# Projections that wait for each pair of input slices, and use eight PSUM banks

**Profile.** One profiled execution on the slowest core, in us unless ns is written; L12 is line 12 of the kernel. 1 busy time (PEld: TensorE's weight loads), 2 busy tenths in 40 slices (PEclk: granted clock), 3 DMA queues, 4 the chain that ended last, 5 costly groups with the idle time before them and its releaser, 6 DMA issues.

```text
span 4107.0 us, 51849 instructions; the slowest of 8 cores (4087.2 to 4107.0 us)
## 1 busy us (share of the span) xinstructions
PE 3252.4 (79%) x19808; PEld 2134.2 (52%) x19808; DVE 1658.6 (40%) x3600; ACT 1368.7 (33%) x2176; POOL 112.2 (3%) x215
## 2 busy tenths in 40 slices
PE   0028988979888888989888898888879888888984
PEld 0016655555555555556555555555555555555552
DVE  2314345261634526163452507254360725336162
ACT  3443233242423323242332314242241424234141
POOL 1100000000000000000000000000000000000000
PEclk6567989999898998989898698989889899988987
DMA  6773331413133241313314141422314142231413
GB/s 208 255 259 122 124 144 72 174 62 155 72 128 139 81 166 62 152 75 124 144 74 173 62 167 60 164 103 93 154 62 167 60 164 103 104 143 62 173 43 133
DMA packets 54162, 511.25 MB, mean 124 GB/s; under 512 B 5792, under 2 KB 5920, under 8 KB 28576
## 3 DMA queue, kind: packets, MB, share of 16 engines
q0 software_dynamic: 30384, 266.35, 16.2%
q1 hardware_dynamic: 23536, 241.58, 16.1%
HBM read 465.97 MB, written 41.94 MB: 124 GB/s over the span
## 4 chain that ended last, share of the span: by engine, by line
PE 62%; DVE 23%; issue 6%; DMA 4%; ACT 4%; DVEq 1%; POOL 0%; ACTq 0%; SPq 0%; POOLq 0%
PE pb L508 34%; PE pb L456 13%; PE pb L659 5%; DVE attn_sb L690 5%; DVE stats L687 5%; PE pb L759 4%; DVE ao_sb L797 2%; PE pb L649 2%; DMA wsc<-pl 2%; PE pb L721 2%; PE pb L401 1%; DVE attnT_sb L732 1%; DVE fml L424 1%; DVE sc L831 1%; DVE x_sb L847 1%
## 5 line engine op out<-in xcount | busy, mean ns | idle before, releaser
L687 DVE TENSOR_REDUCE stats<-pb 128x1 f32<-128x384 f32 (+2 forms) x512 | 269.6, 527 | 882.8 <-PE pb L659 882.8
L759 PE MATMUL pb<-v_sb,attnT_sb 128*128 128x64 f32 x2880 | 476.0, 308 | 84.7 <-DVE attnT_sb L732 83.3
L759 PEld LDWEIGHTS pb<-v_sb,attnT_sb 128*128 128x128 f32 x2880 | 434.3, 224 | 160.4 <-issue 157.5
L701 ACT ACT_TABLE_LOAD x256 | 328.4, 1283 | 524.8 <-DVE attn_sb L690 524.5
L456 PE MATMUL pb<-fmh,slot0h 128*128 128x256 bf16 x1024 | 279.8, 273 | 262.6 <-DMA slot0l<-wsc 262.6
L456 PE MATMUL pb<-fmh,slot1h 128*128 128x256 bf16 x960 | 283.6, 295 | 149.9 <-DVE sc L831 86.9
L508 PE MATMUL pb<-slot2h,fmh 128*128 128x512 bf16 x992 | 375.9, 379 | 13.4 <-ACT ao_sb L888 13.4
L508 PE MATMUL pb<-slot2h,fml 128*128 128x512 bf16 x992 | 375.9, 379 | 0.0
L508 PE MATMUL pb<-slot2l,fmh 128*128 128x512 bf16 x992 | 375.9, 379 | 0.0
L690 DVE TENSOR_SCALAR attn_sb<-pb,stats 128x384 f32<-128x384 f32 (+2 forms) x512 | 303.7, 593 | 56.4 <-DVE stats L687 1.8
L414 ACT ACT_TABLE_LOAD x32 | 41.1, 1283 | 841.1 <-PE pb L401 841.1
(11 more groups left out here) (114 smaller groups left out, 4819.5 us busy)
## 6 DMA issues: line engine op xcount, KB each, us to landing
slot0h<-wsc SPq DMA_DIRECT2D x33, 2048.0 KB, 10.7
slot1h<-wsc SPq DMA_DIRECT2D x33, 2048.0 KB, 10.9
slot0l<-wsc POOLq DMA_DIRECT2D x33, 2048.0 KB, 12.8
slot1l<-wsc POOLq DMA_DIRECT2D x33, 2048.0 KB, 13.0
slot2h<-wsc SPq DMA_DIRECT2D x33, 2048.0 KB, 10.7
slot2l<-wsc POOLq DMA_DIRECT2D x33, 2048.0 KB, 13.2
x_sb<-x POOLq DMA_DIRECT2D x32, 512.0 KB, 6.1
y<-sc POOLq DMA_DIRECT2D x32, 512.0 KB, 3.8
```

Of the source, the lines that this page charges most:

```text
L687: ev[f"mx_{g}_{uu}"] = ve.inc(vector.reduce_max(stats[:, P + up:P + up + 1], kept, axis=AX.X))
L701: ev[f"ex_{g}_{uu}"] = ac.inc(scalar.activation(attn_sb[:, up * SL:up * SL + (c1 - c0 + 1) * 128], attn_sb[:, up * SL:up * SL + (c1 - c0 + ...
L759: ins = tensor.matmul(pb[b_av][:, (h % 8) * DH:(h % 8 + 1) * DH], lhsT, rhs, start=(first_in_bank and ci == 0), stop=(last_in_bank and ci ...
```

**Starting point.**

- time, median of 3 runs: 4374.19 us (4211.11 to 4448.85)
- the profiled execution's own time: 4108.54 us
- its span on the slowest core: 4107.0 us
- spans of the 8 cores: 4087.2 to 4107.0 us
- TensorE matmul busy: 3252.4 us (79%)
- VectorE busy: 1658.6 us (40%)
- ScalarE busy: 1368.7 us (33%)
- TensorE, K/Q matmuls (L456) waiting for VectorE's copy of the output projection (L831): 86.9 us, 15 times

**Task.**

```python
x = x + layernorm(attn(layernorm(x)))        # 16 heads of 64, window of 256, wq wk wv wo
x = x + layernorm(ffn(layernorm(x)))
# ffn(x):
real = x @ cos(theta + theta_noise)
imag = x @ sin(phi + phi_noise)
return sqrt(real * real + imag * imag)
```

**Change tried.** The K and Q projections go round eight PSUM banks instead of four. The K, V, Q, cosine and sine projections wait, ahead of each pair of input slices, for the high and low part of that pair; the wait for the last pair ahead of the first matmul is left out for them. The output projection is as before.

```diff
         def emit_proj_fm(g, use_id, dst_sb, dst_col0, tag, hi_ev, lo_ev, evac_eng,
-                         evac_waits=(), srch=None, srcl=None):
+                         evac_waits=(), srch=None, srcl=None, nbanks=4,
+                         kc_tag=None):
             si = use_id % 3
             for m in range(KC):
-                b = m % 4
+                b = m % nbanks
...
-                    kb.wait(tensor, ac, ev[hi_ev])
-                    kb.wait(tensor, ve, ev[lo_ev])
+                    if kc_tag is None:
+                        kb.wait(tensor, ac, ev[hi_ev])
+                        kb.wait(tensor, ve, ev[lo_ev])
                     kb.bank_wait(tensor, [b])
...
                     for kc in range(KC):
+                        if kc_tag is not None:
+                            kb.wait(tensor, ac, ev[f"{kc_tag}_hi{kc & ~1}"])
+                            kb.wait(tensor, ve, ev[f"{kc_tag}_lo{kc & ~1}"])
...
         def emit_proj_tm(g, use_id, tag, hi_ev, lo_ev, banks, extra_waits=(),
-                         srch=None, srcl=None, tile_waits=None):
+                         srch=None, srcl=None, tile_waits=None, kc_tag=None):
...
-                    else:
+                    elif kc_tag is None:
                         for c_, v_ in extra_waits:
                             kb.wait(tensor, c_, v_)
                         kb.wait(tensor, ac, ev[hi_ev])
...
                     for kc in range(KC):
+                        if kc_tag is not None:
+                            kb.wait(tensor, ac, ev[f"{kc_tag}_hi{kc & ~1}"])
+                            kb.wait(tensor, ve, ev[f"{kc_tag}_lo{kc & ~1}"])
...
             emit_proj_fm(gg, base_use, k_sb, bufg * 2048, f"kp_{gg}",
-                         h_ev, l_ev, "s")
+                         h_ev, l_ev, "s", nbanks=8, kc_tag=f"n1t_{gg}")
             pump_loads(base_use + 4)
-            emit_proj_tm(gg, base_use + 1, f"vp_{gg}", h_ev, l_ev, [0, 1, 2, 3])
+            emit_proj_tm(gg, base_use + 1, f"vp_{gg}", h_ev, l_ev, [0, 1, 2, 3],
+                         kc_tag=f"n1t_{gg}")
...
-            emit_proj_fm(gg, base_use + 2, q_sb, 0, f"qp_{gg}", h_ev, l_ev, "v")
+            emit_proj_fm(gg, base_use + 2, q_sb, 0, f"qp_{gg}", h_ev, l_ev, "v",
+                         nbanks=8, kc_tag=f"n1t_{gg}")
...
             emit_proj_tm(g, cos_use, f"re_{g}", h_ev3, l_ev3, [0, 1, 2, 3],
-                         srch=fmh2, srcl=fml2)
+                         srch=fmh2, srcl=fml2, kc_tag=f"n3t_{g}")
...
             emit_proj_tm(g, cos_use + 1, f"im_{g}", h_ev3, l_ev3, [0, 1, 2, 3],
-                         srch=fmh2, srcl=fml2)
+                         srch=fmh2, srcl=fml2, kc_tag=f"n3t_{g}")
```

**Forecast.** The prediction took TensorE to bound the kernel where the change acts. Its terms, 63 + 27 + 31 = 121 us, led to a forecast of 4250 us, 2.8% faster, between 4090 and 4325.

**After the run.** The edit saved 3.6% of the run time.

The changed kernel is faster: the ratio of its time to that of the kernel before is 0.9641, with a 95% interval of 0.9593 to 0.9689, so 3.6% less. The medians of ten runs each are 3955.67 us and 4244.08 us; on some runs the cores of one die are granted a lower clock, which lengthens the medians, and the ratio leaves those runs out. The span of the profiled execution fell from 4107.0 to 3949.8 us, by 157 us.

What follows compares the result with a forecast made beforehand.

Steps and rivals of the forecast that it cites:

- The wait in K goes with eight banks: K projection: the fifth block's wait for ScalarE's first copy, 63.1 us in 15 blocks, goes with eight banks.
- The gap in K costs clock: K projection: the 96 matmuls after the gap take 12.31 us instead of 10.48, 27 us in 15 blocks.
- The finer waits bring K nothing: Start of K: the 5.8 us wait for the output projection's copies stays; these run after the splits of K's input.
- The wait ahead of the cosine projection shrinks by three subtractions: Ahead of the cosine projection: TensorE waits for the first of four subtractions alone, saving 31 us in 15 blocks.
- The clock lost after this gap I do not count: a shorter gap remains: Cosine projection: the clock lost after its gap, 22.18 against 20.72 us, was left out of the gain.
- the sum of 121: Whole kernel: 63 us of K's wait, 27 of clock after it and 31 ahead of the cosine projection.
- The Q copies that now stand ahead of the transposes: Transposes into banks 4 to 7 must follow Q copies; all but the last are early; no size given.
- The other side, less clock for denser projections: TensorE's busy 3252 us: 5% less clock would cost 163 us, time about 4415; slower by over 2%: chance 0.06.

**Why the prediction was right in its mechanism and too small in its size.**

The main cause of the gain: with eight banks TensorE no longer stands idle inside the K projection, with the finer waits it stands idle for 1.6 us instead of 3.4 ahead of the cosine projection, and in both places it now goes on at full clock and not at half. Of the 157 us that the span lost, about 90 us are idle time (63 in the K projection, 27 ahead of the cosine projection) and about 59 us are clock (25 and 34).

- **The wait in K goes with eight banks: right.** With four banks the fifth block waited 63.1 us in 15 blocks for ScalarE's first copy, which stood behind a square root. With the eight banks put into the kernel before and nothing else, the K projections of 16 blocks fell from 449 to 362 us; the whole change gives 361.
- **The gap in K costs clock: right, 27 us forecast, 25 measured** (88 us off K, less the wait of 63.1). With other matmuls put into the gap and no wait shortened, the 96 matmuls after it took 10.64 us instead of 12.31, which is 1.67 us a block, in 13 of the 15 blocks of the profiled core; the forecast had set them at 10.48 us, half of what 192 take.
- **The finer waits bring K nothing: right.** With them taken out of the changed kernel for K, V and Q, those projections took 364, 332 and 336 us, against 361, 332 and 336. The 86.9 us wait for the copies of the output projection stayed, at 88.4.
- **The wait ahead of the cosine projection shrinks by three subtractions: right, 31 us forecast, 27 measured** (51.3 to 24.4 us). The forecast took three times the 0.69 us of one subtraction; the four overlap and take 2.49 us together, so the last three cost 1.80.
- **"The clock lost after this gap I do not count: a shorter gap remains": this step failed.** The shorter gap, 24.4 / 15 = 1.6 us, was followed by full clock: the granted clock in the first 4 us of the cosine projection was 1.00, and 0.61 before. The 16 cosine projections fell from 383 to 349 us, 34 us that the sum of 121 left out. With that projection's finer waits alone in the kernel before they fell to 351 us, and with the old gaps filled by other matmuls to 348. With the eight banks alone, the gap ahead of them unchanged, they fell to 362: the gap in K had its part in the lost clock, by a way that no run shows. It is the granted clock and not the weights' transfers: two blocks of the run with the banks alone had the same gap of 3.38 us and the DMA engines equally full, and took 20.89 us at a clock of 1.00 and 23.75 us at 0.50.
- **The Q copies that now stand ahead of the transposes: nothing came of them**, as forecast: from Q's first matmul to the first of those transposes it is 336 us in 16 blocks, before and after.
- **The other side, less clock for denser projections, did not come**: the mean granted clock of the profiled core was 0.863 before and 0.882 after.

So the sum was 121 us and the spans differ by 157, of which 34 are the uncounted clock. Attention gave another 12 us (1308 to 1296): its matmuls were busy for 28 us less at a mean granted clock of 0.84 in place of 0.82, and TensorE idle for 16 us more. No run gives a cause; in the other variants attention lay between 1305 and 1317 us. The predicted 4250 us stood on the median of three runs before, 4374.19, so that the 3955.67 us measured lie below it and below its range from 4090; the relative change was forecast at 2.8% and is 3.6%.

The Trainium skill, in TensorE: Matmul & The Clock Gate, "Part 1: The HAM clock gate", says that the clock has an idle and a busy level and that activity lets it rise. The traces agree: 0.50 in the 4 us after a gap of 3.38 us in one block, 1.00 at the start of the cosine projection when the gap ahead of it was filled with other matmuls.

**What to carry to other kernels.**

A gap in TensorE's work costs its own length and, in blocks where the granted clock falls, here 1.7 to 2.9 us more (12.31 against 10.64 us, 23.75 against 20.89); count both when a change shortens or closes a gap. The gap that is left, ahead of K, shows what is still to be had: 88.4 us of waiting and, as K takes 361 us where Q takes 336 for as many matmuls, about 25 us of clock. Look at which instruction the engine that empties PSUM has ahead of its copy: where that is a wait of another chain, banks that are free anyway let the matmuls run on. Waiting for the first piece of an input in place of the last helps only where the last is what arrives last: put in alone, it brought the cosine projection 59 us (27 of waiting, 32 of clock), and it brought K, which waits longer for something else, nothing.

**What the runs showed of the hardware.**

- Gaps of equal length are not equally dear: after 3.38 us of idle time the granted clock was 1.00 in one block and 0.50 in another of the same run. What tells them apart was not tried; the gap in K has to do with it, since after a gap of 3.4 to 3.75 us the cosine projection began at 1.00 in none of 90 cases in the kernel before, and in 62 of 90 once eight banks had closed the gap in K. After the changed kernel's gap of 1.6 us it began at 1.00 every time; the two of 90 that did not followed a gap of 1.95 us.
- ScalarE loads a table ahead of every one of the K projection's copies, though all are the same function: 1.28 us for a copy of 0.38, one copy every 1.70 us. The Trainium skill, in ScalarE: Activation LUTs, "What ACT_TABLE_LOAD costs", gives about 1283 ns for a load, as measured here, and speaks of loads for a switch to a different set, with a further 1380 ns of drain for each; here they come without a switch in sight, and the copy begins within 0.02 us of the load's end.
